# Edge messages of a graph network: attribute product in two float32r passes, parts added by VectorE, one-hot tile widened by GpSimd

## Time and profile before

| what | value |
|---|---|
| time, median of 3 runs | 4157.68 us (4157.32 to 4165.43) |
| profiled execution | 4162.7 us, span 4161.0 us |
| busy over the span | TensorE 80%, VectorE 66%, ScalarE 29%, GpSimd 53% |
| first and last start of the addition first_z, 79 tiles | 854.0 and 1303.1 us |
| busy in the 100 us from 1000 to 1100 | TensorE 100.00, VectorE 99.22, ScalarE 83.24, GpSimd 63.33 us |
| granted TensorE clock in the same 100 us | 1.00 |

### The profile page before, as it was taken

How to read it: one execution, slowest core, us unless ns; L and a number is a source line. 1 busy time by engine, 2 the same in 40 slices (tenths; PEclk the granted TensorE clock), 3 DMA queues, 4 the chain that set the end, 5 groups by cost and what they waited for, 6 DMA issues and landing times. The chain is left out here.

```text
span 4161.0 us, 64472 instructions
## 1 busy us (share of the span) xinstructions
PE 3346.6 (80%) x15056; PEld 2436.2 (59%) x15056; DVE 2761.1 (66%) x6042; ACT 1222.0 (29%) x2877; POOL 2198.0 (53%) x2770
## 2 busy tenths in 40 slices
PE   6999999679997988888564899699600659976798
PEld 4888888545554777776321787588500127742676
DVE  5333333279996899999333899788413658843698
ACT  0111111058886555555110111122100112211222
POOL 1111111376663788887344576566584657755332
PEclk9999999889998999999677999799755879988899
DMA  3333333444443444443267576688400879978798
GB/s 113 118 115 118 116 117 115 153 122 141 140 141 117 126 131 131 131 131 109 78 209 230 162 217 199 188 256 258 125 6 4 247 234 307 306 242 262 248 296 264
DMA packets 380028, 699.30 MB, mean 168 GB/s; under 512 B 88890, under 2 KB 91497, under 8 KB 379818
## 3 DMA queue, kind: packets, MB, share of 16 engines
q1 hardware_dynamic: 313658, 506.57, 37.4%
q0 software_dynamic: 66288, 191.78, 16.4%
HBM read 403.31 MB, written 294.76 MB: 168 GB/s over the span
## 5 line engine op out<-in xcount | busy, mean ns | idle before, releaser
L933 PE MATMUL sums_p_sum<-sums_msg,sums_same 128*128 128x512 f32 x474 | 314.5, 778 | 173.1 <-DMA sums_msg<-x,sums_idx 75.6
L236 PE MATMUL sort_p_out<-sort_w_lo,sort_xT_hi 128*128 128x512 f32 x948 | 371.4, 392 | 0.0
L236 PE MATMUL sort_p_out<-sort_w_hi,sort_xT_hi 128*128 128x512 f32 x948 | 371.2, 392 | 0.0
L430 DVE TENSOR_TENSOR sort_res<-sort_p_out,sort_bias 128x512 f32<-128x512 f32 x158 | 109.3, 692 | 391.3 <-PE sort_p_out L236 391.3
L933 PEld LDWEIGHTS sums_p_sum<-sums_msg,sums_same 128*128 128x128 f32 x474 | 91.4, 228 | 394.9 <-issue 227.4
L533 POOL CAST sort_pos_i<-sort_rank 125x1 int32 (+1 forms) x80 | 17.0, 212 | 571.6 <-DVE sort_rank L419 514.8
L908 DVE COPY sums_res<-sums_p_sum 128x512 f32<-128x512 f32 x237 | 163.3, 689 | 227.0 <-PE sums_p_sum L933 226.3
L236 PE MATMUL sort_p_out<-sort_w_hi,sort_xT_lo 128*128 128x512 f32 x948 | 271.7, 408 | 0.0
L236 PEld LDWEIGHTS sort_p_out<-sort_w_lo,sort_xT_hi 128*128 128x128 f32 x948 | 178.6, 188 | 40.6
L236 PEld LDWEIGHTS sort_p_out<-sort_w_hi,sort_xT_hi 128*128 128x128 f32 x948 | 178.3, 188 | 39.9
L898 ACT CAST sums_same<-all_same 128x128 f32 (+1 forms) x237 | 69.7, 297 | 427.7 <-PE sums_p_sum L933 388.7
(11 more groups left out here) (440 smaller groups left out, 10524.6 us busy)
## 6 DMA issues: line engine op xcount, KB each, us to landing
sums<-sums_res SPq DMA_DIRECT2D x237, 256.0 KB, 4.1
from_src<-sort_res SPq DMA_DIRECT2D x79, 256.0 KB, 2.0
from_dst<-sort_res SPq DMA_DIRECT2D x79, 256.0 KB, 2.6
from_x<-sort_res SPq DMA_DIRECT2D x79, 256.0 KB, 2.0
sums<-messages_res SPq DMA_DIRECT2D x79, 256.0 KB, 2.0
update_fx<-from_x SPq DMA_DIRECT2D x79, 256.0 KB, 2.6
x<-update_res SPq DMA_DIRECT2D x79, 256.0 KB, 3.9
conv_xt<-x SPq DMA_DIRECT2D x79, 256.0 KB, 3.0
```

The costliest lines, as they stand in the source:

```text
L236: ins = nc.tensor.matmul(out, x_half[:, i, :], w_half[:, j, :], start=n == 0, stop=n == len(products) - 1)
L430: nc.vector.tensor_tensor(res[n][s % 2][:, :], p_out[n][:, :], bias[n][:, :], ALU.add)\
L933: nc.tensor.matmul(p_sum[s][:, :], same[s][:, :], msg[s][:, :], start=True, stop=True)\
```

```diff
-        w1 = st.sb("w1", [DE, D])
+        w1, w1_hi, w1_lo = st.sb("w1", [P, D]), st.sb("w1_hi", [P, D], F32R), st.sb("w1_lo", [DE, D], F32R)
...
-        at_rows, at = st.slots(st.sb, "at_rows", 4, [P, DE]), st.slots(st.sb, "at", 2, [DE, P])
+        at_rows, at = st.slots(st.sb, "at_rows", 4, [P, 2, DE]), st.slots(st.sb, "at", 2, [P, P], F32R)
...
             @block.gpsimd
-                    nc.gpsimd.tensor_tensor(part[0][s][:, :], part[0][s][:, :], part[1][s][:, :], ALU.add)\
-                        .then_inc(parts_added, 1)
-
-                over_tiles(pool, NET, 4, (0, stage_and_gather), (3, add_parts))
+                    wait(pool, summed, t - 1)
+                    nc.gpsimd.tensor_copy(same[s % 2][:, :],
+                                          c["same"][:, bass.ds(t, 1), :].rearrange("p o m -> p (o m)"))\
+                        .then_inc(same_made, 1)
+
+                over_tiles(pool, NET, 4, (0, stage_and_gather), (9, spread_same))
...
             @block.vector
+                def rest_of_attr(t, s):
+                    wait(dve, at_hi_made, t + 1)
+                    nc.vector.tensor_tensor(at[s % 2][DE:P, :], p_z[s % 2][DE:P, 0:P], at[s % 2][DE:P, :],
+                                            ALU.subtract).then_inc(at_made, 1)
...
-                def first_z(t, s):
+                def add_source(t, s):
                     wait(dve, z_product, t + 1)
-                    wait(dve, parts_added, t + 1)
+                    wait(dve, gathered[0][s], landed(t, s, 4))
                     wait(dve, first.made, t - 3)
                     nc.vector.tensor_tensor(first.z[s][:, :], p_z[s % 2][:, :], part[0][s][:, :], ALU.add)\
+                        .then_inc(parts_added, 1)
+
+                def add_destination(t, s):
+                    wait(dve, parts_added, t + 1)
+                    wait(dve, gathered[1][s], landed(t, s, 4))
+                    nc.vector.tensor_tensor(first.z[s][:, :], first.z[s][:, :], part[1][s][:, :], ALU.add)\
                         .then_inc(first.z_made, 1)
...
                 over_tiles(dve, NET, 4, (5, lambda t, s: first.product(dve, t, s)),
                            (9, lambda t, s: second.product(dve, t, s)), (6, finish_first), (10, finish_second),
-                           (4, first_z), (8, second_z), (6, rest_of_h))
+                           (4, add_source), (8, second_z), (4, add_destination), (6, rest_of_h),
+                           (3, rest_of_attr))
...
             @block.scalar
-                    nc.scalar.copy(at[s % 2][:, :], p_z[s % 2][0:DE, 0:P]).then_inc(at_made, 1)
-
-                def spread_same(t, s):
-                    wait(act, summed, t - 1)
-                    nc.scalar.copy(same[s % 2][:, :], c["same"][:, bass.ds(t, 1), :].rearrange("p o m -> p (o m)"))\
-                        .then_inc(same_made, 1)
+                    nc.scalar.copy(at[s % 2][:, :], p_z[s % 2][:, 0:P]).then_inc(at_hi_made, 1)
...
             @block.tensor
-                    nc.tensor.matmul(p_z[s % 2][0:DE, 0:P], at_rows[s][:, :], c["ident"][:, :],
-                                     start=True, stop=True).then_inc(at_turned, 1)
+                    nc.tensor.transpose(p_z[s % 2][:, 0:P], at_rows[s][:, :, :].rearrange("p n d -> p (n d)"),
+                                        c["ident"][:, :]).then_inc(at_turned, 1)
...
                     wait(pe, at_made, t + 1)
-                    nc.tensor.matmul(p_z[s % 2][:, :], at[s % 2][:, :], w1[:, :], start=True, stop=True)\
+                    nc.tensor.matmul(p_z[s % 2][:, :], at[s % 2][:, :], w1_hi[:, :], start=True, stop=False)
+                    nc.tensor.matmul(p_z[s % 2][:, :], at[s % 2][0:DE, :], w1_lo[:, :], start=False, stop=True)\
                         .then_inc(z_product, 1)
...
-                over_tiles(pe, NET, 4, (3, turn_attr), (11, add_up), (3, attr_product), (6, turn), (7, multiply))
+                over_tiles(pe, NET, 4, (11, add_up), (3, turn_attr), (6, turn), (7, multiply), (4, attr_product))
```

More of the change, by code:

```diff
@@ L668, in edge_messages @@
     with Stage(nc, "messages") as st:
-        w1 = st.sb("w1", [DE, D])
+        w1, w1_hi, w1_lo = st.sb("w1", [P, D]), st.sb("w1_hi", [P, D], F32R), st.sb("w1_lo", [DE, D], F32R)
+        w1_hi_made, w1_made, at_hi_made = st.sem("w1_hi_made"), st.sem("w1_made"), st.sem("at_hi_made")
         bias = st.sb("bias", [P, D])
@@ L695, in _ @@
             def _(sp):
-                sp.dma_start(w1[:, :], W1[2 * D:2 * D + DE, :]).then_inc(weights, 16)
+                for n in range(2):
+                    sp.dma_start(w1[n * DE:(n + 1) * DE, :], W1[2 * D:2 * D + DE, :]).then_inc(weights, 16)
                 sp.dma_start(bias[:, :], row_of_all(b2)).then_inc(weights, 16)
@@ L703, in load @@
                     wait(sp, at_turned, t - 3)
-                    sp.dma_start(at_rows[s][:, :], sorted_edges[bass.ds(t * P, P), 2:]).then_inc(at_in[s], 16)
+                    for n in range(2):
+                        sp.dma_start(at_rows[s][:, n, :], sorted_edges[bass.ds(t * P, P), 2:]).then_inc(at_in[s], 16)
                 def store(t, s):
@@ L736, in last_gather, with spread_same @@
                     gather(NET - 1, (NET - 1) % 4)
-                def add_parts(t, s):
-                    if isinstance(t, int) and t == NET - 3:
+                def spread_same(t, s):
+                    if isinstance(t, int) and t == NET - 9:
                         last_gather()
-                    for n in range(2):
-                        wait(pool, gathered[n][s], landed(t, s, 4))
-                    nc.gpsimd.tensor_tensor(part[0][s][:, :], part[0][s][:, :], part[1][s][:, :], ALU.add)\
-                        .then_inc(parts_added, 1)
-                over_tiles(pool, NET, 4, (0, stage_and_gather), (3, add_parts))
+                    wait(pool, summed, t - 1)
[3 more added lines that the diff above has]
+                over_tiles(pool, NET, 4, (0, stage_and_gather), (9, spread_same))
             @block.vector
             def _(dve):
-                dve.wait_ge(weights, 32)
+                dve.wait_ge(weights, 48)
+                nc.vector.tensor_copy(w1_hi[:, :], w1[:, :]).then_inc(w1_hi_made, 1)
+                dve.wait_ge(w1_hi_made, 1)
+                nc.vector.tensor_tensor(w1_lo[:, :], w1[0:DE, :], w1_hi[0:DE, :], ALU.subtract).then_inc(w1_made, 1)
+                def rest_of_attr(t, s):
+                    wait(dve, at_hi_made, t + 1)
+                    nc.vector.tensor_tensor(at[s % 2][DE:P, :], p_z[s % 2][DE:P, 0:P], at[s % 2][DE:P, :],
+                                            ALU.subtract).then_inc(at_made, 1)
                 def rest_of_h(t, s):
@@ L807, in _ @@
                            (5, lambda t, s: first.inverse(act, t, s)), (9, lambda t, s: second.inverse(act, t, s)),
-                           (9, spread_same), (6, copy_turned), (12, evacuate),
+                           (6, copy_turned), (12, evacuate),
                            (4, lambda t, s: first.exp(act, t, s)), (8, lambda t, s: second.exp(act, t, s)))
@@ L812, in _ @@
             def _(pe):
-                pe.wait_ge(weights, 32)
+                pe.wait_ge(w1_made, 1)
                 def turn_attr(t, s):
-                    wait(pe, at_in[s], landed(t, s, 4))
+                    wait(pe, at_in[s], 2 * landed(t, s, 4))
                     wait(pe, first.z_made, t - 1)
-                    nc.tensor.matmul(p_z[s % 2][0:DE, 0:P], at_rows[s][:, :], c["ident"][:, :],
-                                     start=True, stop=True).then_inc(at_turned, 1)
+                    nc.tensor.transpose(p_z[s % 2][:, 0:P], at_rows[s][:, :, :].rearrange("p n d -> p (n d)"),
+                                        c["ident"][:, :]).then_inc(at_turned, 1)
                 def attr_product(t, s):
                     wait(pe, at_made, t + 1)
-                    nc.tensor.matmul(p_z[s % 2][:, :], at[s % 2][:, :], w1[:, :], start=True, stop=True)\
+                    nc.tensor.matmul(p_z[s % 2][:, :], at[s % 2][:, :], w1_hi[:, :], start=True, stop=False)
+                    nc.tensor.matmul(p_z[s % 2][:, :], at[s % 2][0:DE, :], w1_lo[:, :], start=False, stop=True)\
                         .then_inc(z_product, 1)
```

## The result

The changed kernel takes 4525.9 us (median of 4 runs, 4522.82 to 4536.49) against 4158.66 us before (4 runs, 4157.32 to 4165.43). The ratio is 1.0884, with a 95% interval of 1.0862 to 1.0906: 367 us slower.

The account below looks back on a forecast made before the run. A ring in which TensorE and VectorE take turns was to bound the stage: 4.04 + 2.61 + 1.88, about 8.5 us a step against 5.76; 76 x 2.8 is 210 us more, so 4368 us, range 4320 to 4440.

Parts of the forecast that it names:

- the ring: TensorE's turns wait for VectorE's finish, add_source for the attribute product behind the twelve products: about 8.5 us against 5.76, some 76 steps.
- its members: In one round: 4.04 us turns through attribute product and signals, 2.61 add_source through exp, 1.88 two products and finish.
- TensorE's turns and products: On TensorE, the four turns and twelve products before the attribute product, taken at 3.34 us a round.
- a fall of the clock: In the stage, TensorE's idle stretches might lower its clock and lengthen the products; only widens the range upward.
- The gain by work: VectorE's finish from 2.17 us to 0.60 without GpSimd's addition; TensorE's attribute product from 1.06 to 0.5.
- The estimate for a kernel in which the two engines do not take turns: If the ring does not hold, VectorE binds at about 5.2 us a step, 4112 us; chance of faster 0.04.

## Why the prediction was right in its direction and wrong in its size

The prediction was 4368 us, with a range of 4320 to 4440; the kernel takes 4525.9 us, where the one before takes 4158.66.

**The main cause is the place of the attribute product in TensorE's list.** In the changed kernel it stands behind the four turns and the twelve products with W2. The turns wait for VectorE's finish of the first mish, and add_source, which stands behind that finish in the same step of VectorE's list, waits for the attribute product. So TensorE and VectorE take turns instead of working side by side. With the attribute product moved ahead of the turns, and all else of the change kept, the kernel took 4154.03 us, and a step 5.63 us instead of 10.46. With TensorE's new order alone put into the kernel before, that kernel took 4455.32 us though no work was added. That part of the prediction held: the ring, its members, and that the loss runs over nearly all steps.

**What went wrong is the length of one round.** The prediction put it at about 8.5 us: 4.04 from TensorE's turns to the next add_source, 2.61 from there to the next product of the mish, and 1.88 from that to the next turns. The step is 10.46 us on average, and one round of the trace has 5.51, 2.84 and 1.98 for the three parts, 10.33 together.

- The mis-sized term is TensorE's turns and products. They were taken at the pace of the full kernel, 3.34 us, and a fall of the clock was left to the upper end of the range and given no term in the sum. In that round of the changed kernel the stretch from the turns to the attribute product took 4.65 us, and the products started 0.42 us apart at first and 0.23 later. The granted clock in the stage was 0.81 to 0.84, where it had been 1.00 before. With TensorE given throw-away products in its waits, the clock was 1.00, the same stretch took 3.26 us, the step fell to 8.91 us and the time to 4414.9 (one run). So the clock is worth about 10.46 - 8.91 = 1.55 us a step, 121 us in 78 steps: about a third of the loss. The distance between products tells the level: 512 columns start 0.43 us apart at 1.2 GHz and 0.23 at 2.4. The Trainium skill, "TensorE: Matmul & The Clock Gate", section "Wait — 56ns, not 53.3ns?", gives 426.7 ns cold and 215.7 ns warm for the same width; the trace agrees on the first and shows 0.23 us for the second, with a change of weights before each product.
- The rest, 8.91 - 8.53 = 0.38 us a step, is for the most part VectorE's order. The prediction let the next mish product wait for the exp alone, 2.61 us after add_source. It started 2.84 to 2.85 us after it, since the two subtractions that make the low halves of the hidden tile and of the attributes stand ahead of it in VectorE's list. The two products then took 1.25 us instead of 1.20, and the finish with the signal to TensorE 0.73 to 0.80 instead of 0.68.
- The upper end of the range, 4440 us, left 72 us for a lower clock, 0.9 us a step; the clock cost 1.55. The ring was also in all 78 steps, and the prediction had counted 76. The 1.55 and 0.38 us in 78 steps and the two steps more come to about 156 us, close to the 158 between 4368 and 4525.9.

**The gain by work was there, but small, and it fell off the path.** The finish of the second mish took 2.17 us in the kernel before, with GpSimd's addition of 1.28 us inside it. Without that addition it took 0.68 us in the changed kernel. The Trainium skill, "SBUF — State Buffer", section "SBUF: two separate sides", says that these two engines share a pair of ports under an exclusive lock; the trace agrees with such a block in that the finish ended 0.57 us after the addition. It does not show which of the two took the ports first: the finish's row starts 0.32 us before the addition's, and yet the finish is the one that took 2.17 us. In the changed kernel this finish stands behind the one that TensorE waits for, in VectorE's own idle time, so nothing of it reaches the end. With the attribute product moved ahead of the turns, the change as a whole gains a little: the kernel took 4154.03 us beside 4161.31, a ratio of 0.9983 (0.9973 to 0.9993). No run shows how much of that comes from the shorter finish and how much from the shorter attribute product. The estimate for a kernel in which the two engines do not take turns, 5.2 us a step and 4112 us, missed too: 5.63 us were measured. VectorE had got one more addition and the rest of the attributes, GpSimd's widening now falls on the finish (0.78 us on average, and 0.82 from start to start), and the subtraction for the hidden tile cost 0.73 to the next start and waited for ScalarE's copy.

The account of the 367 us, from the stage's 78 steps in the profiled executions: 78 x (8.91 - 5.63) = 256 us for the ring at the full clock and 121 us for the clock, less 10 us by which the changed kernel with the attribute product ahead of the turns is shorter than the kernel before (438.8 us against 449.1). The added work has a share in this: with TensorE's new order alone in the kernel before, the loss was 294 us in one run, and the other 71 us (4525.9 against 4455.32) go with the rest of the change. Between VectorE's wait for TensorE and TensorE's wait for it there lie 4.82 us of a round instead of 3.87, and the granted clock is 0.81 to 0.84 instead of 0.85 to 0.86; how the 71 us divide between the two is open.

## What to carry to other kernels

When an operation is moved in an engine's list, write down for each wait in which step its signal is given and in which it is taken; two engines that wait for each other within one step share a ring, and its members add up whatever the engines' loads are. Then price the ring with TensorE's products at the lower clock too, and not only at the clock of the full kernel: here the new idle time cost 1.55 us of a round of 10.46. A product that nothing holds up belongs ahead of one that must wait.

## What the runs showed of the hardware that was not expected

TensorE fell to the lower level, 1.2 GHz, in the rounds of about 10.4 us in which it waited 1.02 us, did one turn of 0.30 us and waited 2.49 us more (granted clock 0.81 to 0.84 over 100 us). In one of these rounds it came back within the twelve products: their starts went from 0.42 to 0.23 us apart. In another they stayed 0.43 us apart to the end of the twelve, and that round took 11.76 us. With the attribute product between the turns and the twelve products, where TensorE waited 1.13 us in a round of about 6.2 us, the clock stayed at 1.00.

Eight more products and one more adding-up product in each step made the kernel faster, 4414.9 us against 4525.9, by filling that idle time.

GpSimd's widening of the one-hot tile, 128x128, took 0.31 us in the changed kernel and 0.62 us with the attribute product ahead of the turns, where it falls on VectorE's finish, which itself took 0.78 us instead of 0.68.
